# Graph attention: tables scattered, weights loaded and row buffers released earlier

**Profile.** The page is one execution under the profiler, slowest core; times in us unless marked ns, Lnnn a source line. Parts: engine busy times, 40 slices in busy tenths (PEclk is TensorE's granted clock), DMA queues, the critical chain, the costliest instruction groups (busy, mean ns, idle before and its releaser), DMA issues. The chain is left out here.

```text
span 3222.4 us, 48879 instructions
## 1 busy us (share of the span) xinstructions
PE 2047.0 (64%) x15339; PEld 1753.6 (54%) x15340; DVE 1734.1 (54%) x4679; ACT 789.1 (24%) x1472; POOL 1767.7 (55%) x1912
## 2 busy tenths in 40 slices
PE   2174000459986999587876689991269995099940
PEld 1163000338874887376766578781258885078830
DVE  6368493457665887598883035554246663101135
ACT  0031000167752000100012245652250112033310
POOL 0376767547775777465641557777367751500046
PEclk9586555779997999798986799996589995599975
DMA  0233000267766555554450301111146660344322
GB/s 9 57 95 36 7 1 20 78 189 211 211 180 182 170 158 158 134 169 125 135 121 17 108 8 11 11 11 11 47 154 188 176 157 7 114 150 145 105 80 80
DMA packets 301494, 324.40 MB, mean 101 GB/s; under 512 B 89876, under 2 KB 264520, under 8 KB 301282
## 3 DMA queue, kind: packets, MB, share of 16 engines
q1 hardware_dynamic: 220178, 177.56, 18.5%
q0 software_dynamic: 71040, 134.50, 16.7%
q10 hardware_dynamic: 10064, 9.70, 1.0%
HBM read 247.48 MB, written 74.09 MB: 100 GB/s over the span
## 5 line engine op out<-in xcount | busy, mean ns | idle before, releaser
L1572 PE MATMUL mix_got<-mix_parts,mix_onehot 128*128 128x256 bf16 x5625 | 679.6, 282 | 119.1 <-ACT mix_onehot L1416 31.1
L1572 PEld LDWEIGHTS mix_got<-mix_parts,mix_onehot 128*128 128x128 bf16 x5625 | 565.2, 101 | 219.4 <-issue 73.1
L1369 POOL DMA_INDIRECT mix_rows<-table,residue x549 | 545.7, 994 | 251.8 <-DVE acc L1636 130.3
L2190 POOL DMA_INDIRECT att_rows<-gat_table,att_slots x304 | 286.9, 944 | 125.0 <-issue 85.3
L192 POOL DMA_INDIRECT slot_table_f<-src_f,slot_i_f x256 | 277.8, 1085 | 115.9 <-issue 76.9
L1620 DVE TENSOR_TENSOR acc<-mix_got,acc 128x1024 f32<-128x1024 f32 (+1 forms) x210 | 232.7, 1108 | 81.8 <-PE mix_got L1572 67.7
L1636 DVE TENSOR_TENSOR acc<-acc,mix_rows 128x256 f32<-128x256 f32 x549 | 229.3, 423 | 77.2 <-DMA mix_rows<-table,residue 48.5
L2217 PE MATMUL att_up<-att_turned,att_w 128*128 128x256 f32 (+1 forms) x832 | 191.0, 384 | 55.7 <-ACT att_turned L2248 30.4
L1369 POOL DMA_INDIRECT sage_rows<-table,residue x183 | 182.7, 998 | 71.6 <-issue 37.0
L1564 PE MATMUL sage_got<-sage_parts,sage_onehot 128*128 128x256 bf16 x1875 | 215.7, 274 | 4.9 <-DVE sage_parts L1602 2.6
L2217 PEld LDWEIGHTS att_up<-att_turned,att_w 128*128 128x128 f32 x832 | 156.7, 197 | 84.2 <-DMA att_b<-in_L_ffn_b_dram 30.8
(11 more groups left out here) (542 smaller groups left out, 3601.8 us busy)
## 6 DMA issues: line engine op xcount, KB each, us to landing
mix_onehot<-kept SPq DMA_DIRECT2D x350, 128.0 KB, 2.7
kept<-mix_onehot SPq DMA_DIRECT2D x175, 128.0 KB, 3.8
sage_onehot<-kept SPq DMA_DIRECT2D x175, 128.0 KB, 2.7
e_w<-in_L_ffn_w_dram SPq DMA_DIRECT2D x32, 512.0 KB, 4.3
mix_source<-chosen SPq DMA_DIRECT2D x90, 128.0 KB, 4.4
sorted_x<-zeros SPq DMA_DIRECT2D x8, 1408.0 KB
e_rows<-sorted_x ACTq DMA_DIRECT2D x37, 256.0 KB
sorted_x<-e_y SPq DMA_DIRECT2D x35, 256.0 KB
```

Source lines behind the costliest of these rows:

```text
L1369: pool.indirect_dma_start(rows[:, i % RING, :], None, table[:, :], bass.IndirectOffsetOnAxis(ap=slots[:, at:at + 1], axis=0)).then_inc(s_r ...
L1572: last = nc.tensor.matmul(got[:, b, j, :], onehot[:, u % UNITS, j * P:(j + 1) * P], parts[:, part, t, :], start=(m == 0 and part == 0), st ...
L2190: pool.indirect_dma_start(rows[:, r, :], None, gat_table[:, :], bass.IndirectOffsetOnAxis(ap=slots[:, quarter, s:s + 1], axis=0)).then_inc ...
```

**Old kernel.**

| what | value |
|---|---|
| time, median of 3 runs | 3224.15 us (3223.24 to 3226.06) |
| the profiled execution | 3224.1 us, its span 3222.4 us |
| TensorE busy | 2047.0 us, 64% |
| VectorE busy | 1734.1 us, 54% |
| GpSimd busy | 1767.7 us, 55% |
| ScalarE busy | 789.1 us, 24% |
| edge gathers of the attention (line 2190) | 304, 286.9 us busy, 944 ns each |
| table scatters (line 2176), own gathers (line 2181) | 25 each, 961 ns and 947 ns each |

**Task.**

```python
h = (x_flat @ W_gat).reshape(M, HEADS, NUM_EXPERTS)
...
a_src = (h * att_src).sum(-1)
a_dst = (h * att_dst).sum(-1)
e = jax.nn.leaky_relu(a_src[src] + a_dst[dst], negative_slope=0.2)
e_max = jax.ops.segment_max(e, dst, num_segments=M)
ee = jnp.exp(e - e_max[dst])
denom = jax.ops.segment_sum(ee, dst, num_segments=M)
alpha = ee / (denom[dst] + 1e-16)
msg = h[src] * alpha[:, :, None]
agg = jax.ops.segment_sum(msg, dst, num_segments=M).reshape(M, HEADS * NUM_EXPERTS) + b_gat
scores = _layernorm(agg, ln_gamma, ln_beta).reshape(M, HEADS, NUM_EXPERTS).mean(1)
...
for ei in range(NUM_EXPERTS):
    g = jnp.where(topk_i == ei, w, 0.0).sum(-1)
    hh = jax.nn.gelu(x @ W1[ei] + b1[ei], approximate=False)
    out = out + g[..., None] * (hh @ W2[ei] + b2[ei])
```

**Change tried.** The projection is unrolled. It reads the tiles without GpSimd's copy, transposes the next four tiles ahead of multiplying these, has its products and transposed tiles in two buffers each, and in its first call also makes the attention sums per group, scatters the rows to the table and loads the experts' weights; the copy of x to device memory moves there too. In the attention `s_used` is raised by four at the start of VectorE's program. EARLY and LATE change. The last indices of the parameter vectors change with them, which is not shown.

```diff
-EARLY, LATE = 0.18, 62
+EARLY, LATE = 0.12, 58
...
-def project(nc, const, name, own, w, width, out, bias=None):
+class Experts:
+    def __init__(self, nc, ctx, w1, b1, w2, b2, saved, x):
+        E, self.M = EXPERTS0, w1.shape[2] // P
+        self.w1, self.b1, self.w2, self.b2, self.saved, self.x = w1, b1, w2, b2, saved, x
+        self.w1_sb = ctx.enter_context(nc.sbuf_tensor("experts_w1", [P, E, 2, self.M * P], F32))
+        self.w2_sb = ctx.enter_context(nc.sbuf_tensor("experts_w2", [P, E, self.M, C], F32))
+        self.b1_sb = ctx.enter_context(nc.sbuf_tensor("experts_b1", [P, E, self.M], F32))
+        self.b2_sb = ctx.enter_context(nc.sbuf_tensor("experts_b2", [P, E, C], F32))
+        self.weights, self.kept = ctx.enter_context(nc.semaphore("experts_weights")), ctx.enter_context(nc.semaphore("experts_kept"))
+    def load(self, sp):
+        for e in range(EXPERTS0):
+            sp.dma_start(self.w1_sb[:, e, :, :], self.w1[e, :, :].rearrange("(k p) n -> p k n", p=P)).then_inc(self.weights, 16)
+            sp.dma_start(self.w2_sb[:, e, :, :], self.w2[e, :, :].rearrange("(k p) n -> p k n", p=P)).then_inc(self.weights, 16)
+            sp.dma_start(self.b1_sb[:, e, :], self.b1[e, :, :]).then_inc(self.weights, 16)
+            sp.dma_start(self.b2_sb[:, e, :], self.b2[e:e + 1, :].to_broadcast([P, C])).then_inc(self.weights, 16)
+        sp.dma_start(self.saved.rearrange("(t p) c -> p t c", p=P), self.x[:, :, :]).then_inc(self.kept, 16)
+    def landed(self, sp):
+        sp.wait_ge(self.weights, 64 * EXPERTS0)
+        sp.wait_ge(self.kept, 16)
+def project(nc, const, name, own, w, width, out, bias=None, att_src=None, att_dst=None, gat_table=None, perm=None, experts=None):
+    tabled = gat_table is not None
+    groups = [(t, min(GROUP, NT - t)) for t in range(0, NT, GROUP)]
     with ExitStack() as ctx:
         k = Kit(nc, ctx, name)
         w_sb = k.sb("w", [P, 2, width])
         bias_sb = k.sb("bias", [P, width])
-        staged = k.sb("staged", [P, GROUP, C])
-        turned = k.sb("turned", [P, GROUP, C])
+        att = k.sb("att", [P, 2, HE])
+        weighted = k.sb("weighted", [P, 2, GROUP, HE])
+        turned = k.sb("turned", [P, 2, GROUP, C])
         flipped = k.ps("flipped", [P, GROUP, 512])
-        product = k.ps("product", [P, GROUP, width])
-        s_w, s_b, s_stage, s_flip, s_turn, s_mm, s_evac, s_pp, s_pt, s_pa, s_pv = (
-            k.sem(n) for n in ("w", "b", "stage", "flip", "turn", "mm", "evac", "pp", "pt", "pa", "pv"))
+        product = k.ps("product", [P, 2, 512])
+        s_w, s_flip, s_turn, s_mm, s_evac, s_ch, s_rows = (k.sem(n) for n in ("w", "flip", "turn", "mm", "evac", "ch", "rows"))
+        blank = k.sb("blank", [1, GROW])
+        s_set, s_pad = k.sem("set"), k.sem("pad")
+        s_table = k.pool_dma_sem("table") if tabled else None
+        out = k.sb("rows", [P, NT, GROW]) if tabled else out
+        loads = 1 + (bias is not None) + 2 * tabled
         block = ctx.enter_context(nc.Block())
         @block.sync
         def _(sp):
             sp.dma_start(w_sb[:, :, :], w.rearrange("(k p) n -> p k n", p=P)).then_inc(s_w, 16)
             if bias is not None:
-                sp.dma_start(bias_sb[:, :], bias.rearrange("(o n) -> o n", o=1).to_broadcast([P, width])).then_inc(s_b, 16)
-        @block.gpsimd
-        def _(pool):
-            def stage(t, n):
-                for u in range(n):
-                    hold(pool, s_flip, t + u + 1, s_pp)
-                    pool.tensor_copy(staged[:, u, :], tile_of(own, t + u)).then_inc(s_stage, 1)
-            every_turn(pool, None, stage)
+                sp.dma_start(bias_sb[:, :], bias.rearrange("(o n) -> o n", o=1).to_broadcast([P, width])).then_inc(s_w, 16)
+            if tabled:
+                for j, v in enumerate((att_src, att_dst)):
+                    sp.dma_start(att[:, j, :], v.rearrange("h e -> (h e)").rearrange("(o n) -> o n", o=1).to_broadcast([P, HE])
+                                 ).then_inc(s_w, 16)
+                sp.wait_ge(s_set, 2)
+                sp.dma_start(gat_table[PAD_ROW:PAD_ROW + 1, :], blank[:, :]).then_inc(s_pad, 16)
+                experts.load(sp)
+                sp.wait_ge(s_pad, 16)
+                experts.landed(sp)
         @block.tensor
         def _(pe):
-            def turn_over(t, n):
+            def turn_over(i):
+                t0, n = groups[i]
                 for u in range(n):
-                    hold(pe, s_stage, t + u + 1, s_pt)
-                    hold(pe, s_turn, t + u + 1, s_pt)
+                    if i > 0:
+                        pe.wait_ge(s_turn, t0 - GROUP + u + 1)
                     for c in range(2):
-                        last = nc.tensor.transpose(flipped[:, u, c * P:(c + 1) * P], staged[:, u, c * P:(c + 1) * P], ident_of(const))
+                        last = nc.tensor.transpose(flipped[:, u, c * P:(c + 1) * P], own[:, t0 + u, c * P:(c + 1) * P],
+                                                   const["ident"][:, :])
                     last.then_inc(s_flip, 1)
-            def multiply(t, n):
-                hold(pe, s_evac, t + GROUP, s_pt)
+            turn_over(0)
+            pe.wait_ge(s_w, 16 * loads)
+            for i, (t0, n) in enumerate(groups):
+                if i + 1 < len(groups):
+                    turn_over(i + 1)
+                if i >= 2:
+                    pe.wait_ge(s_evac, i - 1)
                 for u in range(n):
-                    hold(pe, s_turn, t + u + 1 + GROUP, s_pt)
+                    pe.wait_ge(s_turn, t0 + u + 1)
                     for c in range(2):
-                        last = nc.tensor.matmul(product[:, u, :], turned[:, u, c * P:(c + 1) * P], w_sb[:, c, :],
-                                                start=(c == 0), stop=(c == 1))
-                    last.then_inc(s_mm, 1)
-            pe.sem_inc(s_flip, GROUP)
-            pe.sem_inc(s_mm, GROUP)
-            pe.wait_ge(s_w, 16)
-            def both(t, n):
-                turn_over(t, n)
-                multiply(t, n)
-            every_turn(pe, None, both)
+                        last = nc.tensor.matmul(product[:, i % 2, u * width:(u + 1) * width], turned[:, i % 2, u, c * P:(c + 1) * P],
+                                                w_sb[:, c, :], start=(c == 0), stop=(c == 1))
+                last.then_inc(s_mm, 1)
         @block.scalar
         def _(act):
-            def copy_turned(t, n):
+            for i, (t0, n) in enumerate(groups):
+                if i >= 2:
+                    act.wait_ge(s_mm, i - 1)
                 for u in range(n):
-                    hold(act, s_flip, t + u + 1 + GROUP, s_pa)
-                    hold(act, s_mm, t + u + 1, s_pa)
-                    act.activation(turned[:, u, :], flipped[:, u, 0:C], ACT.Copy).then_inc(s_turn, 1)
-            act.sem_inc(s_turn, GROUP)
-            every_turn(act, None, copy_turned)
+                    act.wait_ge(s_flip, t0 + u + 1)
+                    act.activation(turned[:, i % 2, u, :], flipped[:, u, 0:C], ACT.Copy).then_inc(s_turn, 1)
         @block.vector
         def _(dve):
-            def take(t, n):
-                hold(dve, s_mm, t + n + GROUP, s_pv)
-                if bias is None:
-                    dve.tensor_copy(out[:, bass.ds(t, n), :], product[:, 0:n, :]).then_inc(s_evac, n)
+            chain = Chain(dve, s_ch)
+            dve.wait_ge(s_w, 16 * loads)
+            for i, (t0, n) in enumerate(groups):
+                tiles = slice(t0, t0 + n)
+                dve.wait_ge(s_mm, i + 1)
+                got = product[:, i % 2, 0:n * width].rearrange("p (t c) -> p t c", c=width)
+                if bias is not None:
+                    dve.tensor_tensor(out[:, tiles, :], got, same_for(bias_sb, n), ALU.add).then_inc(s_evac, 1)
                 else:
-                    dve.tensor_tensor(out[:, bass.ds(t, n), :], product[:, 0:n, :], same_for(bias_sb, n), ALU.add).then_inc(s_evac, n)
-            if bias is not None:
-                dve.wait_ge(s_b, 16)
-            dve.sem_inc(s_evac, GROUP)
-            every_turn(dve, None, take)
+                    dve.tensor_copy(out[:, tiles, 0:width], got).then_inc(s_evac, 1)
+                if tabled:
+                    dve.wait_ge(s_evac, i + 1)
+                    for j in range(2):
+                        chain.mark(dve.tensor_tensor(weighted[:, j, 0:n, :], out[:, tiles, 0:HE],
+                                                     att[:, j, :].rearrange("p (o n) -> p o n", o=1).to_broadcast([P, n, HE]), ALU.mult))
+                    chain.wait()
+                    for j in range(2):
+                        chain.mark(dve.tensor_reduce(out[:, tiles, HE + j * HEADS:HE + (j + 1) * HEADS],
+                                                     weighted[:, j, 0:n, :].rearrange("p t (h e) -> p t h e", h=HEADS), AX_X, ALU.add))
+                    chain.wait()
+                    dve.sem_inc(s_rows, n)
+        if tabled:
+            @block.gpsimd
+            def _(pool):
```

(89 more changed lines are left out.)

**Predicted.** The prediction took TensorE to bound the projection and, in place of GpSimd, most of the edge loop, with GpSimd pacing its end. Gains of 22 us there and 1 us in the later projection gave 3224 - 23 = 3201 us, range 3190 to 3213.

**After the run.** Change in run time: -0.91%.

The changed kernel took 3195.07 us (median of 4 runs, 3189.29 to 3196.47) against 3223.69 us for the kernel before (3220.19 to 3226.06). The ratio is 0.9909, 95% interval 0.9892 to 0.9926, so it is 28.6 us faster. The profiled execution took 3193.94 us, its span 3192.2 us.

What follows compares the result with a forecast made beforehand.

Steps and rivals of the forecast that it cites:

- a gain of 22 us in the attention: End of the edge loop: the last edge gather starts near 2233 instead of 2255.6 us.
- 1 us in the later projection: Second projection call: pipelining wins only its start, some 1 us.
- The main cause: Attention start: edge gathers directly follow own gathers, 65 us earlier; experts start near 1782 instead of 1803 us.
- Projection bound by TensorE, about 1 us won in each call: Projection: TensorE is busy all the time at clock 0.50, so pipelining wins some 1 us in each of two calls.
- The scatter follows the projection's pace: First projection: the scatter follows the groups' 5 us pace, ending near 1779 us; own gathers start near 1781, not 1814.
- Most of the 65 us is not kept: Edge loop: TensorE becomes the limit, its halves asking 5.5 us per quarter against GpSimd's 5.0; 22 us remain.
- 88 halves at 3.6 to 3.75 us each: Edge loop on TensorE: after twelve early halves ending near 1832 us, 88 more end near 2158; quarter 58 waits.
- 15 quarters of 5.0 us remain behind the last half: End of edge loop: GpSimd is at most four quarters ahead, so about 15 quarters remain; last gather near 2233 us.
- The strongest way to be wrong: Edge loop: ScalarE's switching or VectorE's bunched takes stall TensorE; 4.2 us per half, last gather near 2277, time 3245 us.

Runs made afterwards that it cites:

- the first series: The changed kernel, first measured against the kernel before: 3195.07 us against 3223.69 us, ratio 0.9909.
- the second: The changed kernel measured again, nothing altered, against the kernel before: 3194.55 us, ratio 0.9899.

**Why the prediction was right in its outcome, and where its steps missed.**

The prediction was 3201 us, 3190 to 3213, by a gain of 22 us in the attention and 1 us in the later projection. The measured time, 3195.07 us, lies in the range. Point by point:

- **The main cause.** The attention stage became 38.9 us shorter (674.7 to 635.8 us from the projection's start to the next layer's weight load), because both chains that meet in the edge loop start earlier. The experts' matmuls start 19.4 us earlier, behind weights that land under the projection. The edge gathers start 63 us earlier: 31 us because the table scatter runs under the projection, 32 us because GpSimd does not wait for its row buffers any more. In the kernel before, VectorE released them only behind its eighteen early halves (a half is one tile's share of one expert), although the own rows had landed some 26 us before (last own gather issued at 1843.8 us, landing within 2.4 us). Its timeline there:

```profile
1872.72 0.42 DVE L2299 TENSOR_TENSOR ping<-att_down,att_b 128x256 f32<-128x256 f32 x1 [1.30 <-PE att_down L2230]
...
1877.29 0.94 POOL L2190 DMA_INDIRECT att_rows<-gat_table,att_slots  x1 [32.60 <-DMA att_tiles<-block_tile_f]
...
1883.69 0.17 DVE L2328 TENSOR_TENSOR att_e<-att_rows,att_own 128x16 f32<-128x16 f32 x1 [9.61 <-DMA att_rows<-gat_table,att_slots]
...
1887.51 5.26 PE L2217 MATMUL att_up<-att_turned,att_w 128*128 128x256 f32 x16 [7.49 <-ACT att_hidden L2257]
```

  GpSimd stood 32.60 us, and the late first rows then stopped VectorE for 9.61 us and TensorE for 7.49 us. From its first expert matmul on TensorE waited 26.3 us in all before, and 3.6 us in the changed kernel, where a stretch of the loop shows it busy 100.00 of 100 us, 94.89 before.
- **Each part undone alone.** With the weights loaded late again the kernel took 3209.5 us (last edge gather 18.5 us later), with the row buffers released late again 3202.9 us (11.4 us later), with the scatter in the attention block again 3200.9 us (9.7 us later). These losses are not to be added up: the last two both show TensorE standing still (7.3 and 17.35 us) until ScalarE, held at the first quarter's exponential, made its next Gelu.
- **Projection bound by TensorE, about 1 us won in each call.** It stayed at 100% and clock 0.50 (1.2 GHz). The first call's last product starts at +35.0 us, before at +35.9, although TensorE waited 3.60 us in it for the attention vectors. The second call took 60.6 us instead of 62.5 from its weight load to the first weight load of the last mixture's experts. Both gains came. The pipelining was not undone by itself.
- **The scatter follows the projection's pace, and the own gathers, experts and edge gathers start near 1781, 1782 and 1812 us.** Against the projection's start that is +46.6, +47.6 and +77.6; measured +48.4, +49.5 and +79.7. All within 2.1 us.
- **Most of the 65 us is not kept, since TensorE becomes the limit.** Shown. The first edge gather starts 63 us earlier, the last 38 us. With LATE at 70 alone, so with fewer halves per quarter, the kernel took 3176.0 us and the last edge gather started at +465.2 instead of +482.9, with GpSimd back at the full 75.6 us busy in 100.
- **88 halves at 3.6 to 3.75 us each, the last near 2158 us (+424).** This is the term that was mis-sized. The last half was taken at +407.7, and the twelfth at +98.1 (predicted +97.6), so a half cost 309.6 / 88 = 3.52 us. The prediction took a group of 16 matmuls at its shown length of 3.62 to 3.72 us; in the trace before, two of them start at 2001.88 and 2005.44 us, 3.56 us apart, and in the changed kernel 3.45. Over 88 halves the difference is the 16 us by which the last half came earlier than predicted. The Trainium skill says why such lengths are no measure: in "Perfetto Trace Analysis", section "Tensor Engine Instruction (MATMUL, LD_WEIGHTS)", the end of a TensorE instruction is estimated and not observed, and its start is that of the prefetch. The trace agrees: groups of 3.62 us follow each other every 3.45 us.
- **15 quarters of 5.0 us remain behind the last half.** Measured from the last half to the last edge gather: 482.9 - 407.7 = 75.2 us. Exact.
- **The strongest way to be wrong, ScalarE's table switches or VectorE's bunched takes stalling TensorE.** It did not come: 100.00 us busy in 100. The table loads took 1283 ns each in both kernels. The Trainium skill, "ScalarE activation tables: per-element evaluation and per-set limits", section "What a function is on this engine", gives the same 1283 ns between functions of different sets. ScalarE was 67.68 of 100 us busy with all of its work, and TensorE waited 3.6 us for it in all. The stop at the first quarter (7.49 us before, 7.30 and 17.35 us with the release or the scatter put back) was no part of the prediction's working; the changed kernel does not have it.
- **What was not in the sum at all.** In the traces the stage gains 38.9 us and the time 30.2, because the projection starts 9.2 us later. That, and the 16 us of the mis-sized term, go in opposite directions; the forecast came out nearer than its terms were, and that part is luck. Between two traces of the changed kernel the start of the projection moved by 3.7 us (1743.6 and 1739.9 us), so a few microseconds are scatter. But not all of it seems to be: the measured times give a gain of 23.9 to 34.8 us in the first series and of 26.5 to 38.7 us in the second (95% intervals), and 38.9 lies outside both, of the second only just. Taking the stage as constant, which two traces of the changed kernel support (635.8 us both times), an estimate from all measured times leaves 2545.5 to 2557.3 us outside the stage in 18 executions of the kernel before (median 2550.4) and 2553.5 to 2562.2 us in 8 of the changed kernel (median 2559.3). So the changed kernel seems to lose some 9 us ahead of or behind the stage, in code that the change leaves as it is or makes shorter; the cause is open. In the changed kernel's first trace the delay had built up step by step: the weight loads of the three layers are issued at 692.9, 1033.4 and 1383.4 us, against 690.5, 1028.0 and 1375.6.

So, each undone beside the other parts, the weights under the projection are worth 24.6 us of the stage (6 of them behind the last edge gather) and 14 us in the measured times, the early release 13.3 and 8 us, the scatter 9.5 and 6 us, the new EARLY and LATE 4.4 us of the stage and nothing in the times (3195.0 us with the old ones). A smaller EARLY would also release the buffers earlier if the release stood behind the early halves; that pair was not tried. LATE was set where TensorE costs 18 us at the last edge gather.

**What to carry to other kernels.**

When two engines share a loop through a quota, work out both paces per turn before giving either a head start: here 88 halves over 58 quarters at 3.5 us ask for 5.3 us of TensorE per quarter where GpSimd needs 5.0, so a lead of GpSimd's is only kept if the quota is spread wider as well. Take the cost of a group of matmuls from the distance between starts, never from the shown length. And where one in-order engine serves both chains, look for the first moment at which it waits for one of them: the other chain then stands too. Here it was ScalarE, with Gelu for the experts and the exponential for the edges: with the row buffers released late it waited 13.70 us for the first quarter, and TensorE stood 7.30 us. Ask also what a release in program order stands behind: in the kernel before, it stood behind 18 halves of the experts' work for most of the 32.60 us that GpSimd waited.

**What the runs showed of the hardware.**

- 4.2 MB of weights and 3.3 MB of copy (by their shapes) under the projection (363 GB/s in the stretch) slowed neither its matmuls (20.00 of 20 us, 98 instructions, as without them) nor GpSimd's scatters (median 958 ns, the same as in the run that had them behind these loads, at 11 GB/s).
- TensorE stayed at clock 0.50 through the whole projection although its rows show it 100% busy, and rose to 1.00 in the experts' matmuls, in both kernels.
- With the row buffers released late TensorE stopped for 7.30 us; its clock was 0.50 behind the stop and 1.00 again some 5 us later.
- A stage of 636 us repeated to 0.1 us between two series, while the layers ahead of it, without a change, moved by 3.7 us between the same two traces.
